# DMA transposes for quantised weights, and another order of attention, q and state in an adaLN block

**Profile.** How to read it: one execution, slowest core, us unless ns; L and a number is a source line. 1 busy time by engine, 2 the same in 40 slices (tenths; PEclk the granted TensorE clock), 3 DMA queues, 4 the chain that set the end, 5 groups by cost and what they waited for, 6 DMA issues and landing times.

```text
span 90.8 us, 1580 instructions
## 1 busy us (share of the span) xinstructions
PE 81.8 (90%) x545; PEld 70.8 (78%) x545; DVE 67.2 (74%) x165; ACT 54.3 (60%) x108; POOL 23.2 (26%) x37
## 2 busy tenths in 40 slices
PE   5986887989879999989999999999999699999960
PEld 5975665777468988969989898888888489899950
DVE  2357799969795466879999499478798898349680
ACT  1304393896767788993439996496958643534000
POOL 6022050936999100000004042400510003330300
PEclk9999999999999999999999999999999999999999
DMA  1799999990000000000000000000000001201143
GB/s 39 222 348 371 410 365 305 331 210 7 0 0 4 4 0 0 0 7 0 0 0 0 0 7 0 0 0 0 0 4 0 0 7 36 80 0 58 37 139 127
DMA packets 7945, 7.08 MB, mean 78 GB/s; under 512 B 2944, under 2 KB 6912, under 8 KB 7936
## 3 DMA queue, kind: packets, MB, share of 16 engines
q1 hardware_dynamic: 7392, 6.96, 24.1%
q10 hardware_dynamic: 544, 0.00, 0.3%
HBM read 5.91 MB, written 1.05 MB: 77 GB/s over the span
## 4 chain that ended last, share of the span: by engine, by line
PE 42%; DVE 24%; ACT 13%; issue 7%; DMA 6%; SPq 2%; POOL 2%; DVEq 0%; ACTq 0%
PE bank L882 22%; PE bank L1073 6%; DMA wm<-in_L_wmod 6%; PE bank L1035 5%; DVE inc_ring L780 4%; PE bank L892 4%; ACT work L535 3%; DVE stats L607 3%; DVE act_lo L649 3%; POOL rstd L400 2%; ACT exp_ring L478 2%; ACT xn L496 2%; DVE h_full L643 2%; DVE k_tok L697 2%; ACT h_full L508 2%
## 5 line engine op out<-in xcount | busy, mean ns | idle before, releaser
L1035 PE MATMUL bank<-act_hi,ffn_hi 128*128 128x512 f32 x44 | 13.5, 395 | 0.0
L1035 PE MATMUL bank<-act_lo,ffn_hi 128*128 128x512 f32 x44 | 13.4, 393 | 0.0
L780 DVE SCALAR_TENSOR_TENSOR inc_ring<-bank,suT,exp_ring 128x512 f32<-128x512 f32 (+1 forms) x12 | 9.0, 751 | 5.3 <-ACT exp_ring L528 2.4
L528 ACT ACTIVATE exp_ring<-bank,sgT 128x512 f32<-128x512 f32 (+1 forms) x12 | 8.0, 680 | 5.9 <-PE bank L1035 5.9
L400 POOL TENSOR_TENSOR rstd<-var_eps,neg_half 128x4 f32<-128x4 f32 x4 | 4.1, 1016 | 27.3 <-DVE var_eps L616 27.3
L882 PE MATMUL bank<-work,act_hi 128*128 128x256 f32 (+1 forms) x48 | 10.4, 325 | 0.1
L415 POOL TENSOR_TENSOR act_lo<-h_full,act_hi 128x512 fp32r<-128x512 f32 x4 | 6.0, 1512 | 17.0 <-ACT h_full L508 17.0
L1035 PEld LDWEIGHTS bank<-act_lo,ffn_hi 128*128 128x128 f32 x44 | 8.3, 188 | 1.8
L535 ACT ACTIVATE work<-inc_ring 128x512 fp32r<-128x512 f32 (+1 forms) x12 | 7.5, 627 | 3.4 <-DVE inc_ring L780 3.4
L1035 PEld LDWEIGHTS bank<-act_hi,ffn_hi 128*128 128x128 f32 x44 | 7.9, 189 | 1.4
L478 ACT ACTIVATE exp_ring<-bank 128x256 f32<-128x256 f32 (+1 forms) x12 | 5.4, 453 | 5.3 <-PE bank L882 2.3
(11 more groups left out here) (97 smaller groups left out, 173.1 us busy)
## 6 DMA issues: line engine op xcount, KB each, us to landing
x_tok<-in_L_attn_x SPq DMA_DIRECT2D x4, 256.0 KB, 4.7
wm<-in_L_wmod SPq DMA_DIRECT2D x1, 1024.0 KB, 8.1
out<-qT SPq DMA_DIRECT2D x8, 128.0 KB, 1.9
w_int<-in_L_ffn_wq_down SPq DMA_DIRECT2D x1, 704.0 KB, 8.5
w_int<-in_L_ffn_wq_gate SPq DMA_DIRECT2D x1, 640.0 KB, 10.0
w_int<-in_L_ffn_wq_up SPq DMA_DIRECT2D x1, 640.0 KB, 10.1
wm<-in_L_wmod SPq DMA_DIRECT2D x2, 256.0 KB, 5.1
w_nat<-in_L_attn_Wk SPq DMA_DIRECT2D x1, 256.0 KB, 4.3
```

Of the source, the lines that this page charges most:

```text
L528: last = act.activation(silu_ring[r, i % RING, :], ps("gate", b, m)[r, :], ACT.Silu, scale=sgT[r, m:m + 1])
L780: last = dve.scalar_tensor_tensor(gu_ring[r, i % RING, :], up, suT[r, m:m + 1], silu_ring[r, i % RING, :], ALU.mult, ALU.mult)
L1035: last = pe.matmul(ps(name, b, m)[:, :], up_weight(weight, names.index(name), k, m), act[:, k, tok], start=step is steps[0], stop=step is ...
```

**Starting point.**

| | before |
|---|---|
| time, median of 3 | 92.66 us (92.41 to 93.84) |
| the profiled execution's own time | 92.63 us |
| its span in the profile | 90.8 us |
| TensorE busy | 81.8 us (90%), 545 matmuls and transposes |
| VectorE busy | 67.2 us (74%) |
| ScalarE busy | 54.3 us (60%) |
| GpSimd busy | 23.2 us (26%) |
| granted TensorE clock | full in all 40 slices |

**Task.**

```python
mod = (_silu(c) @ wmod).reshape(2, 6, 1, -1)
sa, ca, ga, sb, cb, gb = (mod[:, i] for i in range(6))
ga, gb = clamp(ga), clamp(gb)                    # sign(g) * max(|g|, 0.25)
h = _layernorm(x) * (1 + ca) + sa
q, k = elu(h @ Wq.T) + 1, elu(h @ Wk.T) + 1      # per head, Dh = 16
v = h @ Wv.T
kv = einsum('bhtd,bhte->bhde', k, v)
z = 1 / (einsum('bhtd,bhd->bht', q, k.sum(axis=2)) + 1e-6)
x = x + ga * (einsum('bhtd,bhde,bht->bhte', q, kv, z) @ Wo.T)
h = _layernorm(x) * (1 + cb) + sb
W(wq, s) = (wq - 128) * s[:, None]               # wq_gate, wq_up: 704 x 256; wq_down: 256 x 704
x = x + gb * ((silu(h @ W_gate.T) * (h @ W_up.T)) @ W_down.T)
```

**Modification.** GpSimd writes the quantised weights less their zero point as int16 (`ffn_short`); three DMA transposes on SyncE's queue, one for each matrix, turn them in SBUF (`ffn_turned`); ScalarE casts the turned numbers to fp32r in six pieces of 896 columns (`ffn_hi`). The nine groups of TensorE transposes and their PSUM banks are gone. The sums of squares for the branch are taken from the int32 weights, with the zero point as bias. In the branch for wide weights, which these inputs do not take, high and low parts are turned by TensorE. The order changes too: batch 0's state stands after two of batch 1's four k and v tiles, batch 0's attention ahead of batch 1's q, batch 1's state after the transposes of batch 0's attention, and batch 1's attention behind wo of batch 0. VectorE's and ScalarE's orders follow.

```diff
     order += [("hT", 0, 1, k) for k in range(KC)]
     order += [("q", 0, k) for k in range(KC)] + [("mod", 1)]
-    order += [("kv", NT + t) for t in range(NT)] + [("kv_state", 0)]
+    order += [("kv", NT + t) for t in range(2)] + [("kv_state", 0)]
+    order += [("kv", NT + t) for t in range(2, NT)]
     order += [("woT", b) for b in range(B)]
+    order += [("attn", t) for t in range(NT)]
     order += [("q", 1, k) for k in range(KC)]
-    order += [("attn", t) for t in range(NT)] + [("kv_state", 1)]
-    order += [("aT", 0, k) for k in range(KC)]
+    order += [("aT", 0, k) for k in range(KC)] + [("kv_state", 1)]
+    order += [("wo", 0, p) for p in range(NT // 2)]
     order += [("attn", NT + t) for t in range(NT)]
-    order += [("ffnT", j) for j in FFN_FILL[0]]
-    order += [("wo", 0, p) for p in range(NT // 2)]
+    order += [("mod", 2), ("gb_row", 0)]
     order += [("aT", 1, k) for k in range(KC)]
-    order += [("mod", 2)] + [("ffnT", j) for j in FFN_FILL[1]] + [("gb_row", 0), ("pass", KC + 1), ("count", 0)]
-    order += [("ffnT", j) for j in FFN_FILL[2]]
-    order += [("pass", 1)] + [("hT", 1, 0, k) for k in range(KC)] + [("wo", 1, p) for p in range(NT // 2)]
+    order += [("hT", 1, 0, k) for k in range(KC)] + [("count", 0)] + [("wo", 1, p) for p in range(NT // 2)]
...
         def ffn_T(buf, j):
 
             which, i = divmod(j, FW // PIECE)
-            whole = buf[:, which * FW:(which + 1) * FW]
+            at = which * FW + i * PIECE
+            return buf[:, at:at + PIECE].rearrange("p (a n) -> p a n", a=2)
+
+        def cast_blocks(j):
+
+            which, half = divmod(j, 2)
+            whole = ffn_turned[:, which * FW:(which + 1) * FW]
+            to = ffn_hi[:, j * CAST:(j + 1) * CAST]
             if which < 2:
-                return whole.rearrange("p (k h) -> p k h", k=KC)[:, :, i * 2 * P:(i + 1) * 2 * P]
-            return whole[:, i * PIECE:(i + 1) * PIECE].rearrange("p (a n) -> p a n", a=2)
+                return to, whole[:, half * CAST:(half + 1) * CAST]
+            tiles = slice(half * MC // 2, (half + 1) * MC // 2)
+            return (to.rearrange("p (m d r) -> p m d r", d=KC, r=P),
+                    whole.rearrange("p (d m r) -> p m d r", d=KC, r=P)[:, tiles, :, :])
 
...
         def up_weight(buf, which, k, m):
-            at = which * FW + k * HIDP + m * P
+            at = which * FW + (m * KC + k) * P
             return buf[:, at:at + P]
...
+            for which in range(3):
+                one = slice(which * FW, (which + 1) * FW)
+                sp.wait_ge(ffn_short_ready, (which + 1) * FW // PIECE)
+                sp.dma_start_transpose(ffn_turned[:, one].rearrange("p (g r) -> p g r", r=P),
+                                       ffn_short[:, one]).then_inc(ffn_turned_in[which], 16)
...
                     pool.wait_ge(ffn_tail_in, 2 * 16)
-                pool.tensor_scalar(nat_blocks(ffn_nat, j), nat_blocks(w_int, j), -float(ZERO_POINT), 1.0,
-                                   ALU.add, ALU.mult).then_inc(ffn_nat_ready, 1)
+                pool.tensor_scalar(nat_blocks(ffn_short, j), nat_blocks(w_int, j), -float(ZERO_POINT), 1.0,
+                                   ALU.add, ALU.mult).then_inc(ffn_short_ready, 1)
...
             def sum_squares(which):
 
-                act.wait_ge(ffn_nat_ready, (which + 1) * FW // PIECE)
+                act.wait_ge(bias_ready, 1)
+                act.wait_ge(ffn_short_ready, (which + 1) * FW // PIECE)
                 for i in range(2 * which, 2 * which + 2):
                     if i:
                         act.wait_ge(square_sum_ready, i)
-                    act.activation(squares[:], ffn_nat[:, i * FW // 2:(i + 1) * FW // 2].bitcast(F32), ACT.Square,
+                    act.activation(squares[:], w_int[:, i * FW // 2:(i + 1) * FW // 2], ACT.Square,
+                                   bias=minus_zero_point[:, 0:1],
                                    accum_out=square_sum[:, i:i + 1]).then_inc(square_sum_ready, 1)
 
...
             def ffn_out(j):
-                hi_of(ffn_hi_ready, ffn_T(ffn_hi, j), "ffnT", j)
+
+                act.wait_ge(ffn_turned_in[j // 2], 16)
+                act.activation(*cast_blocks(j), ACT.Copy).then_inc(ffn_hi_ready, 1)
...
                 hi_of(w_hi_ready, wo_hi[b], "woT", b)
             for k in range(KC):
                 q_out(1, k)
+            for k in range(KC):
+                hi_of(a_hi_ready, act_hi[:, k, 0:T], "aT", 0, k)
             for which in range(1, 3):
                 sum_squares(which)
-            for k in range(KC):
-                hi_of(a_hi_ready, act_hi[:, k, 0:T], "aT", 0, k)
-            for j in FFN_FILL[0]:
+            ffn_out(0)
+            mod_rows_out(2)
+            for j in range(1, 3):
                 ffn_out(j)
+            normalise(1, 0)
             for k in range(KC):
                 hi_of(a_hi_ready, act_hi[:, k, T:2 * T], "aT", 1, k)
-            mod_rows_out(2)
-            for j in FFN_FILL[1]:
+            h_out(1, 0)
+            for j in range(3, NCAST):
                 ffn_out(j)
-            normalise(1, 0)
             wait_filled(act, "gb_row", 0)
             act.activation(gbs[:].rearrange("p b n -> p (b n)"), ps("gb_row", 0)[:, :], ACT.Copy).then_inc(gbs_ready, 1)
-            ffn_out(FFN_FILL[2][0])
-            h_out(1, 0)
-            for j in FFN_FILL[2][1:]:
-                ffn_out(j)
...
             for t in range(2):
                 phi(k_tok[:, NT + t, :], C)
+            dve.wait_ge(const_ready, 4)
+            head_states(0)
             for t in range(2, NT):
                 phi(k_tok[:, NT + t, :], C)
-            dve.wait_ge(const_ready, 4)
-            head_states(0)
             for b in range(B):
                 lo_of(w_hi_ready, KC + 2 + b, w_lo_ready, wo_lo[b], wo_hi[b], "woT", b)
             for half in range(2):
+                attention(0, half)
                 phi(qT[:, half, T:2 * T], T)
-                attention(0, half)
+            attention_split(0)
             head_states(1)
-            attention_split(0)
-            for half in range(2):
-                attention(1, half)
-            widest_weight()
             for half in range(2):
                 residual(0, half)
                 sums(1, 0, half)
             statistics(1, 0)
+            attention(1, 0)
+            normalise(1, 0)
+            attention(1, 1)
+            modulation_copied(1)
             attention_split(1)
-            normalise(1, 0)
-            modulation_copied(1)
+            widest_weight()
+            h_split(1, 0)
             wide_partitions()
-            h_split(1, 0)
...
-            def ffn_transposed(j):
-                pe.wait_ge(ffn_nat_ready, j + 1)
-                fills(transposed(("ffnT", j), ffn_piece(j), F32R, ident_r), "ffnT", j)
...
             modulation(1, [*range(GA, SB), *range(GB, GB + KC)])
             h_split(1)
-            for t in range(NT):
+            for t in range(2):
                 kv_project(NT + t)
                 if t == 0:
                     modulation_turned(1)
             pe.wait_ge(phi_ready, NT)
             pe.wait_ge(v_ready, NT)
             kv_state(0)
+            for t in range(2, NT):
+                kv_project(NT + t)
             for b in range(B):
                 pe.wait_ge(wo_gated_ready, (b + 1) * KC)
                 fills(transposed(("woT", b), [wo_gated[:, b, o, k * P:(k + 1) * P] for k in range(KC) for o in range(KC)]), "woT", b)
+            attention(0)
             for o in range(KC):
                 q_project(1, o)
-            attention(0)
+            attn_transposed(0)
             pe.wait_ge(phi_ready, NT + KC + NT)
             pe.wait_ge(v_ready, NTILE)
             kv_state(1)
-            attn_transposed(0)
-            attention(1)
-            for j in FFN_FILL[0]:
-                ffn_transposed(j)
             pe.wait_ge(w_lo_ready, KC + 1 + B)
             pe.wait_ge(a_lo_ready, KC)
             for p in range(NT // 2):
                 out_project(0, p)
-            attn_transposed(1)
+            attention(1)
             modulation(2, range(SB, GB))
-            for i in FFN_FILL[1]:
-                ffn_transposed(i)
-            modulation_turned(2)
             pe.wait_ge(gb_scaled_ready, 1)
             wait_free(pe, "gb_row", 0)
             for b in range(B):
                     at = b * C + k * P
                     last = pe.transpose(ps("gb_row", 0)[:, at:at + P], gb_scaled[:, k, b:b + 1].broadcast_to([P, P]), ident[:])
             fills(last, "gb_row", 0)
+            modulation_turned(2)
+            attn_transposed(1)
+            h_transposed(1, 0)
             pe.wait_ge(too_wide_ready, 1)
             wait_free(pe, "count", 0)
             fills(product(ps("count", 0)[:, 0:2], [(ones[:], too_wide[:])]), "count", 0)
-            for j in FFN_FILL[2]:
-                ffn_transposed(j)
-            h_transposed(1, 0)
-            pe.wait_ge(count_ready, 1)
```

(68 more changed lines are left out.)

**Effect.** The edit cost 2.9% of the run time.

The changed kernel took 95.93 us (median of 10 executions, 94.59 to 98.74) beside 93.16 us before (median of 10, 92.37 to 94.39). The ratio is 1.029, with a 95% interval of 1.022 to 1.037, taken over undisturbed executions alone: slower. The profiled execution took 95.87 us, its span is 94.1 us.

The account below looks back on a forecast made before the run. It took TensorE as the apparent limit where the change acts, with VectorE nearly one. Attention 2.6 us, less 1.2 for the earlier wo and 0.9 for filled idle time, gave +0.5: 92.66 to about 93.2 us, range 90.6 to 95.4.

Parts of the forecast that it names:

- TensorE's freed 3.1 us turn into waits: From attention to the first gate product: the 3.1 us of weight transposes taken off TensorE become waits for VectorE.
- the transposes are hidden: DMA transposes of the weights: they start many microseconds before their tiles are needed, so they were counted as costing nothing.
- the casts cost ScalarE what the copies had cost: ScalarE's casts replacing its PSUM copies: they move the same elements, so they were counted as even.
- the two attention halves add 2.6 us to VectorE's chain behind wo of batch 0: VectorE behind wo of batch 0: each half of batch 1's attention costs 1.30 us, two cost 2.6 us.
- VectorE's idle stretch of 1.25 us would absorb 0.9 us of this: VectorE's chain behind wo of batch 0: 0.9 us of its one 1.25 us idle stretch gets filled.
- wo of batch 0 ends 1.2 us earlier: TensorE: no longer behind batch 1's attention products and a transpose group, it ends 1.2 us earlier, allowing for its later operand.
- the predicted 0.5 us: Net change of the whole kernel: 2.6 - 1.2 - 0.9 = +0.5 us, from 92.66 to about 93.2 us.
- a slow DMA transpose that holds ScalarE: ScalarE's queue ahead of batch 1's copies: a slow transpose gives 95 us or more; chance of slower overall 0.28.

**Why the prediction was wrong.**

The main cause of the loss is the new order of the work: batch 1's attention now stands in VectorE's chain behind the output projection (wo) of batch 0, and that chain became 3.2 us longer. Idle matmuls were put into TensorE's gaps of the changed kernel; in the one profiled execution of that kernel, with the clock full throughout the work, the chain from VectorE's first residual of batch 0 to the low part of h took 11.99 us in place of 8.74 us. It began 0.92 us earlier, and VectorE's last operation of the kernel ended 2.15 us later. The best executions agree: at full clock the changed kernel took 94.6 us where the kernel before took 92.3 to 92.7 us. With the DMA transposes kept and every engine's order put back, it took 92.63 us at nearly full clock, so at that clock the transposes cost nothing that shows.

In the changed kernel's own profile the lower clock comes on top. The first gate product began 3.66 us later than before; with the clock kept full it began 2.52 us later, so 1.1 us go with the clock, by one profile of each.

The medians hold a part that is not explained. With the DMA transposes kept and the order put back the median of six was 93.82 us beside 92.60 us of the kernel before, 1.2 us more, though the gate product (54.70 and 55.16 us in two profiles, 54.68 us before) and VectorE's last operation (88.33 and 88.71 us, 88.66 us before) hardly moved. In one of the two profiles all of the added time lies behind that last operation. In the changed kernel too, four executions with a mean clock of 0.989 to 0.997 took 95.88 to 96.21 us, beside two of 94.6 us at 1.0. How much of the medians is a late end and how much is the clock stays open.

**That TensorE's freed 3.1 us turn into waits** was right. With the DMA transposes kept and the order put back TensorE waited 0.66 us for ScalarE and 1.80 us for VectorE in the place of the transposes, and the gate product moved by 0.02 us. The stretch looked bound by TensorE, which had no gap in it, but VectorE was as full and set the end. That the transposes are hidden was right: they landed about 4 us after issue, the last of them more than 13 us before the first cast. So was that the casts cost ScalarE what the copies had cost (4.7 against 4.9 us busy).

**That the two attention halves add 2.6 us to VectorE's chain behind wo of batch 0** was right. They took about 1.3 us each there, 2.7 us with the small gaps between operations.

**That VectorE's idle stretch of 1.25 us would absorb 0.9 us of this** is the first step that failed; it absorbed 0.3 us. In the changed kernel VectorE still stood idle for 0.91 us in this chain, in another place: the low part of batch 1's attention needs ScalarE's copies, those need TensorE's transposes, and those need the attention half that VectorE has just finished. An idle stretch that ends on another engine's answer is not free room; the new work brought a round trip of its own.

**Two costs in the chain were not in the sum.** The test of the weights, which VectorE had done ahead of its first residual, now stands in the chain: 0.3 us. And VectorE's cast of h to its high part took 1.10 us in place of 0.43 us, because it ran beside GpSimd's low part of h (55.01 to 56.30 us); before, the cast was over at 53.12 us and GpSimd began at 53.56 us. The Trainium skill, in "SBUF — State Buffer", section "Who interferes with whom", says that casts of VectorE which use both port pairs contend with GpSimd, and that the later one blocks fully. The trace agrees with that rule: the cast that began at 55.49 us ended 0.3 us behind GpSimd's operation. In all eight profiles of this case the cast took 1.08 to 1.10 us where GpSimd had begun before it (four kernels) and 0.43 us where it had not (four). That it was the port is argued from these overlaps, not isolated by a run.

**That wo of batch 0 ends 1.2 us earlier** held in part. With the idle matmuls, in the execution whose clock stayed full, VectorE's first residual began 0.9 us earlier than before (44.18 against 45.10 us). In the profiled execution of the changed kernel it began 0.26 us later, because the half clock came ahead of it.

The sum with the measured terms at full clock is 2.7 for attention, less 0.9 for the earlier start, less 0.3 for the shorter idle stretch, plus 0.7 for the cast and 0.3 for the test: 2.4 to 2.5 us in place of the predicted 0.5 us. Measured, the low part of h ended 2.3 us later (56.17 against 53.84 us), and the chain that ended last goes through it. The gate product did not wait for it. It follows wo of batch 1 on TensorE, which began 1.98 us later than before, since it needs the low part of batch 1's attention (ready at 53.3 us) and stands behind the test; the rest of its 2.52 us came while wo of batch 1 ran and at the branch, 0.27 us of it idle.

**The moved q and states** I had counted only as a delay of wo's operand. Alone, on top of the DMA transposes, they gave 94.25 us at nearly full clock, 1.6 us more than the DMA transposes without them. There the state product of batch 1 stands behind the transposes of batch 0's attention, and batch 1's attention products began at 43.21 us and not 40.52 us. Nor did batch 0's attention gain from its earlier place. In the changed kernel the state of batch 0 pushed two k and v tiles back; ScalarE idled 2.24 us for them, so its copies of wo's weights began at 34.83 us and not 32.78 us, VectorE waited 2.23 us for those, and batch 0's attention, which TensorE had ready earlier, reached VectorE at 36.6 us, no earlier than before (36.0 us). Batch 1's attention moved alone cost more: 95.18 us at full clock. The two together took 94.6 us, less than the sum, so the shares of the two moves cannot be added. I read this as batch 1's state product, moved behind the transposes, filling part of the wait of 2.45 us ahead of wo that the other move opens; no run isolates that.

**TensorE's clock** was not in the sum at all. In the changed kernel's profile the granted clock was 0.50 from 40.3 to 43.6 us, the lower of its two levels (1.2 in place of 2.4 GHz), after waits of 0.42 and 1.17 us in which TensorE did nothing; the state product there took 3.59 us and not 1.95 us, 1.64 us lost, of which 1.1 us reached the gate product. The Trainium skill, in "TensorE: Matmul & The Clock Gate", section "What's actually happening", describes the two levels and says that activity releases the throttle; the trace agrees on both levels. Before the change the clock was full in the profile. Three further kernels show a fall during the work, each behind a wait of TensorE: with batch 1's attention moved alone behind one of 2.45 us, with q and the states moved alone behind one of 1.35 us, and with the new order but TensorE's own transposes behind one of 2.11 us. I had named as the danger a slow DMA transpose that holds ScalarE; 95 us came, but from here and from the order. Idle matmuls kept the clock full in one profiled execution and did not lower the median of four (96.02 us).

**What to carry to other kernels.**

An engine without a gap is not yet the limit: with 3.1 us taken from TensorE the gate product stood still, because VectorE behind it was as full. Before work is moved behind another stage, walk the receiving chain engine by engine and count the round trips that the work brings with it, not only its own duration; here 2.6 us of attention made the chain 3.2 us longer, with 0.91 us of waiting still in it. Look also at what the moved work brings side by side on two engines: one cast went from 0.43 to 1.10 us. And idle time made on TensorE is not free even where it is off the path, since the clock may fall to half behind it; here that cost the gate product 1.1 us.

**What the runs showed of the hardware that was not expected.**

- The end of the span varies by about 1.5 to 2 us with nothing in the work to account for it. From VectorE's last operation to the end it was 2.1 us in the profile of the kernel before and 2.2 us after, but 4.1 us with the DMA transposes alone and 3.6 us with the idle matmuls; the landing of the slowest store was 2.7, 2.8, 3.6 and 3.1 us. The kernel before shows such a spread itself: on one chip 92.44 to 92.56 us in three executions and 93.85 to 94.20 us in four, of which three had a mean clock above 0.99. None of those slower ones has a profile, so that they have the same cause is argued only.
- Two waits of 0.42 and 1.17 us were followed by 3.3 us at half clock in the changed kernel, while with batch 1's attention put back ahead of wo of batch 0, after waits of 0.41 and 1.17 us at the same place, the clock stayed full there and fell only behind a wait of 1.35 us later on.
- A mean clock below full need not mean slower work: with the DMA transposes alone one execution had a mean of 0.988, and its clock was full until 90 us, after VectorE's last operation at 88.33 us.
- Each DMA transpose of 128 x 1536 int16 elements (384 KB) landed 3.7 to 4.2 us after issue, less than the 4.9 us of a plain load of 256 KB from HBM at the start, while other loads were in flight. The Trainium skill says in "Advanced Engine Details and Errata", section "X-Bar Transpose (TRN2)", that such transfers are as fast as regular ones; in landing time this trace does not speak against it, though the two were not measured side by side. The rate, at most 223 GB/s in slices of 0.4 us, lies below the 350 to 400 GB/s that it expects; with about 4,700 packets for 1.18 MB these were small transfers.
